# One indirect DMA of expert rows at a time beside attention

### Which function is being tuned?

```python
x = conv_attention_block(x)          # x: (8, 128, 32, 32): two kinds of attention, feed-forward, group norms
t = to_tokens(x)                     # 1024 tokens of 128 channels for each image
t = t + attention(layer_norm(t))     # 8 heads of 16 channels
# mixture of experts: 8 experts, each token goes to its best two
flat_x = layer_norm(t).reshape(-1, D)
raw_weights = softmax(flat_x @ gate_w + gate_b)
top_w, top_idx = top_k(raw_weights, 2)
gate_output = (one_hot(top_idx, 8) * top_w[..., None]).sum(axis=-2)
h = gelu(einsum('td,edh->teh', flat_x, w1) + b1)
expert_out = einsum('teh,ehd->ted', h, w2) + b2
t = t + einsum('ted,te->td', expert_out, gate_output)
```

### Which lines change?

Beside attention a each scatter, and beside attention b each gather, but the first of its 16, is issued only when all earlier ones have completed. The two reciprocal roots move to earlier places among the gathers: the first from ahead of gather 12 to ahead of gather 5, the second from behind the last gather to ahead of gather 10. In the blocks without the attention concerned the DMAs are issued back to back as before.

```diff
@@ gather_rows
                 for k in range(2):
                     for t in range(NT):
-                        if token and front and (k, t) == (1, NT // 2):
+                        if token and front and (k, t) == (0, 5):
                             rstd("pre_rstd", 1)
+                        if token and front and (k, t) == (1, 2):
+                            rstd("norm_rstd", 1)
+                        if token and (k, t) != (0, 0):
+                            pool.wait_ge(rows_gathered, 16 * (NT * k + t))
                         pool.indirect_dma_start(
                             out=routed[:, k, t, :], out_offset=None, in_=y_dram,
@@ scatter, in pool_program
                 for k in range(2):
                     for t in range(NT):
+                        if conv and (k, t) != (0, 0):
+                            pool.wait_ge(rows_scattered, 16 * (NT * k + t))
                         pool.indirect_dma_start(
                             out=x_dram, out_offset=bass.IndirectOffsetOnAxis(ap=slot_u[:, k, t:t + 1], axis=0),
@@ front part, in pool_program
             if front:
                 if not (token and experts):
                     rstd("pre_rstd", 1)
-                rstd("norm_rstd", 1)
+                    rstd("norm_rstd", 1)
```

### What did one profiled run look like?

How to read it: one execution, slowest core, us unless ns; L and a number is a source line. 1 busy time by engine, 2 the same in 40 slices (tenths; PEclk the granted TensorE clock), 3 DMA queues, 4 the chain that set the end, 5 groups by cost and what they waited for, 6 DMA issues and landing times. The chain is left out here.

```text
span 3302.4 us, 41775 instructions
## 1 busy us (share of the span) xinstructions
PE 2789.3 (84%) x14912; PEld 1129.9 (34%) x14912; DVE 2155.3 (65%) x4063; ACT 1681.3 (51%) x2470; POOL 561.8 (17%) x499
## 2 busy tenths in 40 slices
PE   4896897989879899798979898798997989888845
PEld 1222222353225333262223632254332632226225
DVE  4655876568765787567775687647875587746620
ACT  1362555546555466454555565554654545545523
POOL 3000122023010130103220130101301023100222
PEclk9697899999999899998999999998999989999967
DMA  4002310273004430163202720045301542017124
GB/s 106 1 2 45 59 21 14 81 179 57 11 30 139 106 65 2 52 179 72 37 14 65 193 53 17 14 140 121 65 2 52 168 72 48 12 42 199 25 70 146
DMA packets 155230, 229.16 MB, mean 69 GB/s; under 512 B 24368, under 2 KB 72432, under 8 KB 154912
## 3 DMA queue, kind: packets, MB, share of 16 engines
q1 hardware_dynamic: 146848, 209.78, 25.4%
q0 software_dynamic: 8192, 16.79, 1.9%
HBM read 174.29 MB, written 52.20 MB: 69 GB/s over the span
## 5 line engine op out<-in xcount | busy, mean ns | idle before, releaser
L1174 ACT ACTIVATE prob<-ps 128x1024 f32<-128x1024 f32 x1024 | 998.6, 1022 | 743.2 <-PE ps L900 572.9
L1369 DVE TENSOR_REDUCE blockmax<-ps 128x1 f32<-128x512 f32 x1696 | 1111.1, 684 | 399.8 <-PE ps L724 346.9
L724 PE MATMUL ps<-ks,qs 96*128 96x512 bf16 x1696 | 665.4, 410 | 183.3 <-DVE blockmax L1369 117.3
L900 PE MATMUL ps<-qs,ks 99*128 99x512 bf16 x2048 | 623.6, 395 | 2.2 <-ACT prob L1174 1.0
L724 PEld LDWEIGHTS ps<-ks,qs 96*128 96x128 bf16 x1696 | 157.5, 99 | 816.3 <-DVE blockmax L1369 630.9
L1221 ACT ACTIVATE prob<-ps,b1t 128x128 f32<-128x128 f32 x736 | 210.3, 369 | 165.3 <-PE ps L1010 165.2
L917 PE MATMUL ps<-prob,va_b 128*32 128x512 f32 x2048 | 287.7, 635 | 5.3 <-ACT prob L1174 5.3
L917 PE MATMUL ps<-prob,va_a 128*32 128x512 f32 x2048 | 283.2, 626 | 0.0
L605 POOL TENSOR_TENSOR rs<-vn,vec 128x1 f32<-128x1 f32 (+1 forms) x40 | 40.2, 1005 | 1425.7 <-DVE vn L1312 1016.3
L900 PEld LDWEIGHTS ps<-qs,ks 99*128 99x128 bf16 x2048 | 195.7, 101 | 238.3 <-issue 61.7
L1366 DVE TENSOR_REDUCE blockmax<-ps 128x2 f32<-128x1024 f32 x128 | 156.9, 1226 | 134.0 <-remote 82.8
(11 more groups left out here) (230 smaller groups left out, 3081.8 us busy)
## 6 DMA issues: line engine op xcount, KB each, us to landing
parts_dram<-parts SPq DMA_DIRECT2D x32, 768.0 KB, 5.0
ks<-parts_dram SPq DMA_DIRECT2D x192, 128.0 KB, 4.5
qs<-parts_dram SPq DMA_DIRECT2D x192, 128.0 KB, 6.6
shared<-in_w SPq DMA_DIRECT2D x96, 256.0 KB
prob<-in_w SPq DMA_DIRECT2D x96, 256.0 KB, 3.3
routed<-in_w SPq DMA_DIRECT2D x80, 256.0 KB, 3.6
xe<-in_w SPq DMA_DIRECT2D x48, 256.0 KB
oatt<-in_w SPq DMA_DIRECT2D x48, 256.0 KB, 3.0
```

The lines of the kernel that those rows point to most:

```text
L724: pe.matmul(ps[:, MX + n % 2, :], qs[0:ROWS, slot, h, tile * P:(tile + 1) * P], ks[0:ROWS, slot, h, cols(k)], start=True, stop=True).then_ ...
L900: mm = pe.matmul(ps[:, SC + h, :], ks[:, slot_of(a, g), h, t * P:(t + 1) * P], qs[:, slot_of(a, g), h, cols(q)], start=True, stop=True)
L1174: act.activation(prob[:, n % 3, 2 * pr:2 * pr + 2, :], ps[:, SC + 2 * pr:SC + 2 * pr + 2, :], ACT.Exp, scale=HD ** -0.5).then_inc(exp_done ...
L1369: dve.tensor_reduce(blockmax[:, unit_of(j), cell_of(j), k:k + 1], ps[:, MX + n % 2, :], AX.X, ALU.max).then_inc(blocks_used[f], 1)
```

### How fast was the old version?

| | |
|---|---|
| time, median of 3 runs | 3160.8 us (3151.51 to 3165.61) |
| span of the profiled execution | 3302.4 us |
| TensorE busy | 2789.3 us, 84% |
| VectorE busy | 2155.3 us, 65% |
| ScalarE busy | 1681.3 us, 51% |
| GpSimd busy | 561.8 us, 17% |
| 128 indirect scatters (L641), GpSimd time | 125.5 us |
| 128 indirect gathers (L616), GpSimd time | 122.3 us |
| DMA engines, mean share of the software queue | 1.9% |

### Faster or slower?

The kernel now needs 0.9% more time.

The change made the kernel slower by 0.9%: 3188.68 us in the median (3184.39 to 3195.39, 4 runs) against 3156.2 us (3151.51 to 3165.61, 4 runs), a ratio of 1.009 with a 95% interval from 1.0063 to 1.0117. The profiled span of the changed kernel is 3187.1 us, as long as its timed runs. That of the kernel before was 3302.4 us, 146 us above its timed runs. So the two recordings, laid side by side, show a gain of 115 us where the timed runs show a loss of some 30. That a span is longer than the timed execution because every instruction is recorded does not hold here: in every later execution for which both are on record, the span is 1.7 to 1.8 us shorter than the time (3187.1 against 3188.86 us for this one). The 3302.4 us are the exception, not the rule.

A forecast was written before the change was run, and what follows sets the result against it. It took engines to be starved of instructions beside indirect DMAs, not bandwidth-limited. 11 plus 7 us over seven images gave 126 us, less a fifth 100 us: from 3160.8 us timed to 3060 us, range 2985 to 3150.

The forecast's parts named there:

- About 11 us are lost for each image: Beside the 16 back-to-back scatters TensorE is busy only 10.62 of 23 us, losing about 11 us per image.
- some 7 us at the gathers: Beside the gathers VectorE has 14.51 us of work in 25 us against 24.87 in 29 afterwards; some 7 us could return.
- wait called remote: Near the end of the scatter stretch VectorE stands 9.36 us for something called remote, going on shortly after the last scatter.
- a fifth: Taken off the 126 us, leaving 100 us, because the profiler may enlarge stalls and the GpSimd chain may eat gather gains.
- the whole sum of 126 us: Expected gain before the discount: 11 us at the scatters plus 7 us at the gathers, for seven images.
- Engines starved of their own instructions: Beside indirect DMAs, instruction fetches wait behind their backlog; with one DMA in flight, fetches can pass between two.
- Still ahead of the subtraction at 1163.02 us.: On GpSimd, 16 serial gathers take about 43 us in place of 20, ending at 1152, or 1158 with two powers.
- two small powers between them: Small GpSimd operations among the gathers, moving the chain's end from 1152 to some 1158 us.
- The scatters would run from 1321 to 1364 us, and their rows are read only behind attention.: Serial scatters on GpSimd would span 1321 to 1364 us, with their rows read only behind attention.
- The way to end slower.: GpSimd reaches the subtraction 10 us late in seven images, stalls being the profiler's alone: about 3225 us; slower had chance 0.09.

### Why was the prediction wrong?

**The cause of the measured outcome.** GpSimd works in program order, and the waits between the gathers make it late for two pieces of work that VectorE needs: the reciprocal roots of the group norms and the third part of the keys. VectorE waits 26.6 us for the roots, where the unchanged kernel has 8.1 us, and 13.2 us for the subtraction, where it has none: 31.7 us more, against 32.5 us measured. VectorE then keeps TensorE waiting, and TensorE's granted clock falls from 0.951 to 0.943 over the span: of a span 37.8 us longer, 17.5 us are idle time of TensorE and 20.3 us the same matmuls taking longer. So the near equality of 31.7 and 32.5 is partly chance; that these two waits set the loss off is shown by moving the work. With the gathers alone serialised the kernel took 3190.6 us, all of the loss. With the scatters alone serialised it took 3156.3 us against 3160.0, none of it. With every DMA still alone in flight, but the first root one gather earlier and the first subtraction ahead of the last gather, it took 3166.7 us; with only the subtraction moved, 3178.9 us.

**"About 11 us are lost for each image" at the scatters, and some 7 us at the gathers.** This step failed, and it carried the sign. The standstill was in one recording of the kernel before, 3302.4 us long, and not in its timed runs near 3156 us. The forecast counted VectorE's and TensorE's standstill beside the indirect DMAs as time that spacing the DMAs would win back. Recorded once more, unchanged, the kernel had a span of 3149.3 us, no wait called remote, and 19.20 us of TensorE time in the 23 us beside the scatters where the first recording had 10.62 us. The changed kernel, with serial scatters, had 19.52 us there. There was nothing to win back. The prediction named the warning itself, 3302.4 against 3160.8 us, and took off only a fifth for it. The excess of 142 us was larger than the whole sum of 126 us; that the excess was the standstill should have been the first hypothesis, and a gain of nothing the likeliest case.

**"Engines starved of their own instructions" behind the backlog of indirect DMAs.** No run shows this, and it is no rule of back-to-back issue. Three later recordings had back-to-back scatters, gathers or both, and none had the standstill. What set off the first recording stays open.

**"Still ahead of the subtraction at 1163.02 us."** This failed too, by the same recording. The forecast had GpSimd free for the subtraction 49 us behind the first gather. In one image it came 49.0 us behind it (1079.59 to 1128.60), in the other five 51.0 to 52.4 us. That it came so close is partly luck: 16 times 2.56 us is 41 and not 43, the two powers added 1.9 us in that image and not 6, and the first two gathers took 5.4 us more than two undisturbed ones. The deadline was wrong. In that image 53.7 us lay between the first gather and the subtraction in the stretched recording, but 44.8 us in the undisturbed one, and 44.8 to 47.0 us over its six images. The sum counted on the standstill's end for the gain and kept its length for the slack: had it taken the 7 us out of both, the subtraction would have come out late by some 2 us.

**The root's place ahead of gather 5.** The prediction only spoke of "two small powers between them" and did not ask when VectorE needs them. By the waits this was the larger part, 18.5 of 31.7 us more. By the times the two parts weigh about the same: moving the subtraction took the ratio from 1.009 to 1.0052, and moving the first root one gather earlier as well took it to 1.0016. What is left goes with the second root, for which VectorE then waits 2.3 to 2.8 us in four of six images. The first two gathers took 6.6 and 4.2 us beside other traffic instead of 2.56, so the first root started at 1096.74 us and VectorE waited 2.42 us for it in that image, and up to 4.84 us in others.

**"The scatters would run from 1321 to 1364 us, and their rows are read only behind attention."** This held: the last scatter was issued 38 us behind the first (42 in one image) and not 43, and serial scatters alone gave a ratio of 1.000.

**The way to end slower.** The route was named rightly, GpSimd late for the subtraction while the stalls were the profiler's alone, but with 10 us an image it was sized at 3225 us. Measured were 31.7 us of waiting in all, over six images about 5 us each, and 3188.7 us. The forecast gave a slower kernel a chance of 0.09.

### What carries over to other kernels?

When a profiled span is several per cent above the timed runs of the same kernel, first ask which stalls make up the difference, and take another recording before a change is built on them. A wait between DMAs that one engine issues delays everything behind it in that engine's program: for each later operation compare its new start with the moment when its consumer needs it, and take both from the same undisturbed recording. If the DMAs must be spaced, put the due work between them early enough, with the first DMAs counted at what they take beside other traffic.

### What did the runs show that was not expected?

One recording of an unchanged program had VectorE and ScalarE standing still together for some 10 us near each block of scatters (in one image VectorE 9.36 us and ScalarE 11.89 us, going on at 1344.0) and a span of 3302.4 us; the next recording of the same program had none of it and 3149.3 us. Also, 16 indirect scatters back to back slow the rest of this kernel no more than 16 in single file: 117 against 119 matmuls in the 23 us from the first scatter on, and a ratio of the times of 1.000 (0.9985 to 1.0014).

TensorE's granted clock differs between images of one and the same program: in the second recording of the unchanged kernel it is 0.75 over the 34 us from the first gather in three images and 0.87 to 0.90 in three. Two neighbouring images, with 0.75 and 0.90, took 208.1 and 202.9 us from the first gather to the next first scatter.
